# A transformer kernel's program order planned from other durations, and its normalisation on another engine

### What is the reference?

```python
def reference(x, ...):            # x: [8, 1024, 256] f32, 16 heads of 16
    x = x + attn0(layernorm(x), w_qkv, w_out)
    x = x + mumoe(layernorm(x), proj, C1, Win1, Wout1, C2, Win2, Wout2)
    x = x + attn1(layernorm(x), Wq_down, ..., Wv_up, Wc)
    x = x + moe(layernorm(x), Ws1, Ws2, W1, W2, Wr)

def layernorm(x):
    return (x - mean(x)) / sqrt(var(x) + 1e-5)

def attn(x):                      # attn0; attn1 builds q, k, v by two products each
    q, k, v = split(x @ w_qkv)    # and turns half of each head of q and k (rotary)
    att = einsum('bhqd,bhkd->bhqk', q, k) * 0.25
    att = softmax(where(causal, att, -inf), axis=-1)
    return einsum('bhqk,bhkd->bhqd', att, v) @ w_out

def mumoe(x):                     # a: entmax-1.5 of layernorm(x @ proj), 16 wide
    h = gelu((([x, 1] @ Win1) * (a @ C1)) @ Wout1.T)        # 1024 wide
    return (([h, 1] @ Win2) * (a @ C2)) @ Wout2.T

def moe(x):                       # routed part counts only where trunc(prob) > 0
    return relu(x @ Ws1)**2 @ Ws2 + routed(x, W1, W2, trunc(top2 softmax of x @ Wr))
```

### What does the change do?

The durations in the plan are replaced (TIMES, the terms in Plan, a separate model of the DMA queue in `transfer`), and waits that the kernel makes are put into the plan (values before their slot is free, loads before their slot is written out). The ranks of ready items change: late scores go from 5 to 4, transposed scores from 6 to 5, a pair of "pv" steps from 0 to 5.5, steps of a chain that are due from 4 to 6. A chain that is empty takes the steps of the next window at once (EARLY). LEAD, how far ahead the scores for the maxima are wanted, goes from 7 to 9 us of the plan. The normalisation moves from VectorE, (x - mean) * rstd, to ScalarE, x * rstd + shift; shift = -mean * rstd is one more small operation on GpSimd behind the inverse root, and -mean one more on VectorE. The mask product on TensorE (L1029) is as it was. The declarations of shift, minus and ln_root, and the function values_before, which only moves up in the file, are left out here.

```diff
 LAG = 2
-LEAD = 7.0
+LEAD = 9.0
 PACE = 0.9
...
             steps += [([("qk_", b, l, c, m, w)], "" if m or w else "+scratch"), ([("qk", b, l, c, m, w)], "")]
+    old = values_before(b, l, c)
+    if old:
+        steps.append(("after", ("pv", UNIT[old[0], old[1], NG - 1, old[2]], TT - 1)))
     for tp in range(TPC // 2):
...
 def loaded(b, c):
-    return [([("load", b, c)], ""), ([("stat", b, c)], "")]
+    n = NC * b + c - X_SLOTS
+    before = [("after", ("out", n // NC, n % NC))] if n >= 0 else []
+    return before + [([("load", b, c)], ""), ([("stat", b, c)], "")]
 TIMES = {
-    "load": (0.0, ("SP", 6.0)), "stat": (0.0, ("DVE", 2.3)), "rstd": (0.0, ("POOL", 1.0)), "norm": (0.0, ("DVE", 0.9)),
-    "xt": (0.5, ("ACT", 0.6)), "yt": (0.5, ("ACT", 0.6)), "qk_": (0.86,), "qk": (0.86, ("ACT", 0.9)),
-    "rot": (0.0, ("DVE", 1.6), ("POOL", 1.4)), "add": (0.0, ("DVE", 0.75)), "p0": (0.0, ("ACT", 0.6)),
-    "rest": (0.0, ("POOL", 1.25)), "p1": (0.0, ("ACT", 0.6)), "p2": (0.0, ("POOL", 1.25)),
-    "v_": (0.86,), "v": (0.86, ("ACT", 0.6)), "ao_": (0.86,), "ao": (0.86, ("DVE", 1.8)),
-    "logit_": (0.5,), "logit": (0.5, ("DVE", 1.2)), "epow": (0.0, ("POOL", 1.0)), "ent": (0.0, ("DVE", 1.2)),
-    "eroot": (0.0, ("POOL", 1.0)), "at": (0.5, ("ACT", 0.6)), "g": (0.86, ("ACT", 0.6)), "h1_": (0.86,),
-    "h1": (0.86, ("DVE", 0.75)), "hid": (0.86, ("ACT", 0.6)), "z": (0.86,), "fo": (0.9, ("DVE", 1.8)),
-    "keep": (0.0,), "route_": (0.5,), "route": (0.5, ("DVE", 0.9)), "up_": (0.86,), "up": (0.86, ("ACT", 0.6), ("DVE", 0.8)),
-    "gate": (0.0, ("ACT", 0.3), ("DVE", 1.3)), "down": (0.9, ("DVE", 0.7)), "out": (0.0,),
+    "load": (0.0, ("SP", 6.0)), "stat": (0.0, ("DVE", 2.2)), "rstd": (0.0, ("POOL", 1.35)), "norm": (0.0, ("ACT", 0.8)),
+    "xt": (0.44, ("ACT", 0.6)), "yt": (0.44, ("ACT", 0.6)), "qk_": (0.86,), "qk": (0.86, ("ACT", 0.9)),
+    "rot": (0.0, ("DVE", 1.5), ("POOL", 1.0)), "add": (0.0, ("DVE", 0.68)), "p0": (0.0, ("ACT", 0.63)),
+    "rest": (0.0, ("POOL", 1.16)), "p1": (0.0, ("ACT", 0.63)), "p2": (0.0, ("POOL", 1.16)),
+    "v_": (0.86,), "v": (0.86, ("ACT", 0.6)), "ao_": (0.86,), "ao": (0.86, ("DVE", 1.9)),
+    "logit_": (0.89,), "logit": (0.89, ("DVE", 1.7)), "epow": (0.0, ("POOL", 1.0)), "ent": (0.0, ("DVE", 1.6)),
+    "eroot": (0.0, ("POOL", 1.0)), "at": (0.44, ("ACT", 0.6)), "g": (1.05, ("ACT", 0.6)), "h1_": (0.86,),
+    "h1": (0.86, ("DVE", 0.75)), "hid": (0.86, ("ACT", 0.6)), "z": (0.86,), "fo": (0.86, ("DVE", 1.9)),
+    "keep": (0.0,), "route_": (0.89,), "route": (0.89, ("DVE", 1.1)), "up_": (0.86,), "up": (0.86, ("ACT", 0.6), ("DVE", 0.75)),
+    "gate": (0.0, ("ACT", 0.3), ("DVE", 1.6)), "down": (0.86, ("DVE", 0.7)), "out": (0.0,),
 }
+OVERLAP = {"ACT": 0.1, "DVE": 0.08, "POOL": 0.0, "SP": 0.0}
+SEEN = 0.06
 HOP = 0.2
...
     def on(self, engine, start, time):
-        self.busy[engine] = max(self.busy[engine], start) + time
-        return self.busy[engine] + HOP
+        begin = max(self.busy[engine], start)
+        self.busy[engine] = begin + time - OVERLAP[engine]
+        return begin + time + SEEN
+    def transfer(self, start, number, time):
+        begin = max(self.busy["SP"], start)
+        self.busy["SP"] = begin + 0.5 * number + 0.1
+        self.moving = max(self.moving, begin + 1.3) + time
+        return max(self.moving, begin + 1.5) + 0.3
     def head(self, n):
...
             if item[0] == "p2":
-                self.parts[item[1:]] = self.on("SP", time, 1.2) + 2.5
+                self.parts[item[1:]] = self.transfer(time, 3.6 if item[5] else 1, 2.2 if item[5] == 0 else 5.3)
             self.put(item, time)
...
             self.order.append(("ld", u))
-            self.loads[u] = self.on("SP", start, 6 * 0.6) + 3.0
+            self.loads[u] = self.transfer(start, 6, 7.9 if UNITS[u][3] else 5.3)
             self.next_load += 1
     def score(self):
...
         diagonal = BANK * p + width == P * (i + 1)
-        self.pe = max(self.pe, self.score_time()) + width / 2300 + (0.09 if diagonal else 0.02)
-        end = self.on("DVE", self.pe + HOP, 0.12 + width / 1000)
+        self.pe = max(self.pe, self.score_time()) + width / 2400 + (0.06 if diagonal else 0.003)
+        end = self.on("DVE", self.pe + HOP, 0.15 + width / 960)
         self.ring.append(end)
...
         self.put(("mt", u), end)
-        self.rows[u] = self.on("SP", end, 0.6) + 2.2
+        self.rows[u] = self.transfer(end, 1.4, 0.1)
     def scores_t_time(self, u, j, h):
...
     def scores_t(self, u, j, h):
...
         a, z = query_range(j, c)
-        self.pe = max(self.pe, self.scores_t_time(u, j, h)) + (z - a) / 2300
-        end = self.on("ACT", self.pe + HOP, 0.04 + (z - a) / 1000)
+        self.pe = max(self.pe, self.scores_t_time(u, j, h)) + (z - a) / 2400 + 0.003
+        end = self.on("ACT", self.pe + HOP, 0.17 + (z - a) / 1200)
         self.st.append(end)
...
         if j // TPC == c:
-            end = self.on("POOL", end, 0.32)
+            end = self.on("POOL", end, 0.29)
         self.steps[u, j] = end
...
     def weigh_pair(self):
-        self.weigh()
-        self.weigh()
-    def weigh(self):
+        self.weigh(False)
+        self.weigh(False)
+    def weigh(self, alone=True):
         u, j = self.held[0]
...
         a, z = query_range(j, UNITS[u][3])
-        self.pe = start + 4 * (z - a) / 2400 + 0.2
+        self.pe = start + 4 * (z - a) / 2400 + 0.02 + (0.2 if alone else 0.1)
         self.pvs.append(self.pe + HOP)
...
         total += DENSE * unit_work(u)
-    todo = windows()
+    todo = [list(window) for window in windows()]
     window_end = 0
...
     while main or todo or any(plan.chains) or plan.held or plan.outputs:
-        if todo and (not main or position >= window_end):
-            passes, *beside = todo.pop(0)
-            for n in range(2):
-                plan.chains[n] += beside[n]
-            for step in beside[1]:
-                if step[0] != "after" and step[0] and step[0][0][0] == "qk_" and step[1]:
-                    for w in range(2):
-                        plan.chains[2 + w] += splits(*step[0][0][1:4], w)
+        begin = todo and (not main or position >= window_end)
+        for n in range(2):
+            if todo and (begin or EARLY and not plan.chains[n]):
+                beside, todo[0][1 + n] = todo[0][1 + n], []
+                plan.chains[n] += beside
+                for step in beside:
+                    if step[0] != "after" and step[0] and step[0][0][0] == "qk_" and step[1]:
+                        for w in range(2):
+                            plan.chains[2 + w] += splits(*step[0][0][1:4], w)
+        if begin:
+            passes = todo.pop(0)[0]
             units = [UNIT[b, l, g, c] for b, l, c in passes for g in range(NG)]
...
         if pair is not None:
-            choices.append((pair, 0, plan.weigh_pair, ()))
+            choices.append((pair, RANK['pair'], plan.weigh_pair, ()))
         elif time is not None:
-            choices.append((time, 10, plan.weigh, ()))
+            choices.append((time, RANK['single'], plan.weigh, ()))
         if plan.waiting:
-            choices.append((max(plan.waiting[0][1], plan.ring_time()), 1, plan.max_rows, ()))
+            choices.append((max(plan.waiting[0][1], plan.ring_time()), RANK['mt'], plan.max_rows, ()))
         if plan.outputs:
-            choices.append((max(plan.outputs[0][1], plan.ring_time()), 2, plan.normalise, ()))
+            choices.append((max(plan.outputs[0][1], plan.ring_time()), RANK['nm'], plan.normalise, ()))
         for n in range(2, 4):
...
                 if time < NEVER:
-                    choices.append((time, 3 if burst else 4 if due else 8, "chain", (n,)))
+                    choices.append((time, RANK['burst'] if burst else RANK['due'] if due else RANK['chain'], "chain", (n,)))
         time = plan.score_time()
         if time is not None:
-            choices.append((time, 5 if late(plan.s_unit, len(plan.s_items)) > 0 else 7, plan.score, ()))
+            choices.append((time, RANK['late'] if late(plan.s_unit, len(plan.s_items)) > 0 else RANK['s'], plan.score, ()))
         if main and "gelu" not in plan.locks and position < window_end:
...
             if time is not None:
-                choices.append((time, 6, "st", main[0]))
+                choices.append((time, RANK['st'], "st", main[0]))
         if not choices:
...
     return order[:last + 1] + [("flag",)] + order[last + 1:]
+RANK = dict(mt=1, nm=2, burst=3, late=4, st=5, pair=5.5, due=6, s=7, chain=8, single=10)
+EARLY = True
 IDLE, FINISH = [], []
...
                 act.activation(turned[:, turned_slot(key), kd, :], pt, ACT.Copy).then_inc(read_out(item), 1)
+            normed = []
+            def normalised(n, b, c, a):
+                i, src = NC * n + c, x[:, x_slot(b, c)]
+                if a == 0:
+                    act.wait_ge(ln_rstd, LN["rstd", n, b, c] + 1)
+                    if normed:
+                        bk, k = PLACE["xt", *normed[-1], KD - 1]
```

(46 more changed lines are left out.)

### What did one profiled run look like?

How to read it: one execution, slowest core, us unless ns; L and a number is a source line. 1 busy time by engine, 2 the same in 40 slices (tenths; PEclk the granted TensorE clock), 3 DMA queues, 4 the chain that set the end, 5 groups by cost and what they waited for, 6 DMA issues and landing times.

```text
span 3422.5 us, 59720 instructions
## 1 busy us (share of the span) xinstructions
PE 3100.3 (91%) x19319; PEld 1476.2 (43%) x19319; DVE 2443.0 (71%) x6387; ACT 1927.9 (56%) x4092; POOL 1070.7 (31%) x2476
## 2 busy tenths in 40 slices
PE   5899899998999989999899898999989999899997
PEld 3444444444444444434444354444544445344443
DVE  4776686857777577866778567785777847777683
ACT  2456555565465655656556565556655566455654
POOL 2225421345123441324313243132521325213321
PEclk8999999999999999999999999999999999999998
DMA  5415232235222451234413243232442325322240
GB/s 153 105 47 123 65 74 53 65 92 129 50 46 76 107 119 34 58 80 108 102 39 90 56 105 91 56 76 64 108 94 46 81 63 126 66 61 60 57 98 14
DMA packets 241216, 268.54 MB, mean 78 GB/s; under 512 B 19568, under 2 KB 208912, under 8 KB 240912
## 3 DMA queue, kind: packets, MB, share of 16 engines
q1 hardware_dynamic: 240912, 264.66, 32.5%
HBM read 162.35 MB, written 100.66 MB: 77 GB/s over the span
## 4 chain that ended last, share of the span: by engine, by line
PE 60%; DVE 19%; ACT 7%; DMA 6%; issue 4%; SPq 3%; POOL 1%; ACTq 0%; POOLq 0%; DVEq 0%
PE ps L1064 12%; PE ps L1027 10%; PE ps L1047 10%; DVE mx L1573 10%; PE ps L1001 6%; PE ps L993 5%; ACT probs L1336 4%; DMA stk_k<-k 4%; PE ps L1136 3%; PE ps L1131 3%; PE ps L1029 2%; PE ps L1123 2%; PE ps L981 1%; PE ps L1101 1%; DMA stk_q<-mT 1%
## 5 line engine op out<-in xcount | busy, mean ns | idle before, releaser
L1573 DVE TENSOR_REDUCE mx<-ps 128x1 f32<-128x512 f32 (+3 forms) x3072 | 1533.0, 549 | 503.9 <-PE ps L1029 353.5
L1336 ACT ACTIVATE probs<-ps 128x512 f32<-128x512 f32 (+3 forms) x3072 | 1382.2, 491 | 840.9 <-PE ps L1047 820.2
L1490 POOL TENSOR_SCALAR_AFFINE_SELECT probs<-probs 128x128 f32<-128x128 f32 x2048 | 604.9, 305 | 1763.8 <-ACT probs L1336 1734.7
L1027 PE MATMUL ps<-stk_k,stk_q 112*128 112x512 bf16 (+3 forms) x3072 | 882.2, 332 | 124.5 <-DVE mx L1573 69.1
L1047 PE MATMUL ps<-stk_q,stk_k 115*128 115x512 bf16 (+3 forms) x3072 | 893.1, 334 | 78.3 <-ACT probs L1336 47.8
L1064 PE MATMUL ps<-probs,vaug 128*17 128x512 f32 (+3 forms) x6144 | 629.3, 501 | 12.6 <-ACT probs L1336 6.8
L1047 PEld LDWEIGHTS ps<-stk_q,stk_k 115*128 115x128 bf16 x3072 | 273.5, 99 | 604.1 <-ACT probs L1336 419.0
L1027 PEld LDWEIGHTS ps<-stk_k,stk_q 112*128 112x128 bf16 x3072 | 296.1, 98 | 505.9 <-issue 337.5
L1029 PE MATMUL ps<-mask_b,ident_b 128*128 128x128 bf16 x2048 | 440.2, 222 | 0.0
L993 PE MATMUL ps<-turned,wqkv 128*128 128x512 f32 x512 | 265.7, 619 | 3.4 <-ACT turned L1286 1.6
L1029 PEld LDWEIGHTS ps<-mask_b,ident_b 128*128 128x128 bf16 x2048 | 201.5, 98 | 124.8 <-issue 39.6
(11 more groups left out here) (145 smaller groups left out, 2646.2 us busy)
## 6 DMA issues: line engine op xcount, KB each, us to landing
k<-parts SPq DMA_DIRECT2D x128, 384.0 KB, 3.4
stk_q<-q SPq DMA_DIRECT2D x256, 192.0 KB, 4.1
stk_k<-k SPq DMA_DIRECT2D x128, 384.0 KB, 6.0
q<-parts SPq DMA_DIRECT2D x64, 384.0 KB, 2.9
stk_k<-k SPq DMA_DIRECT2D x128, 192.0 KB, 4.3
x<-in_L_attn_x SPq DMA_DIRECT2D x16, 512.0 KB, 4.2
k<-parts SPq DMA_DIRECT2D x64, 128.0 KB, 3.4
stk_q<-q SPq DMA_DIRECT2D x128, 64.0 KB, 6.7
```

The source lines that it names most:

```text
L1027: ins = pe.matmul(out, q, stk_k[0:ROWS_S, slot, h, BANK * p:BANK * p + width], start=True, stop=not diagonal)
L1336: act.activation(probs[:, step % PBUF, h, cols], st_bank[n % len(ST_BANKS)][:, cols], ACT.Exp, scale=SCALE)\
L1490: pool.affine_select(out=diag, in_=diag, compare_op=ALU.is_ge, fill=0.0, base=0, pattern=[[1, P]], channel_multiplier=-1).then_inc(p_ready, 1)
L1573: dve.tensor_reduce(mx[:, h, i - TPC * c, p:p + 1], s_bank[n % len(S_BANKS)][:, 0:dict(score_parts(i))[p]], AX.X, ALU.max).then_inc(s_drai ...
```

### How long did it take before?

| | before |
|---|---|
| median time | 3432.05 us |
| the profiled execution's own time | 3424.19 us |
| its span | 3422.5 us |
| granted TensorE clock, mean | 0.974 |
| TensorE matmuls, busy | 3100.3 us (91%), 19319 instructions |
| VectorE, busy | 2443.0 us (71%) |
| ScalarE, busy | 1927.9 us (56%) |
| GpSimd, busy | 1070.7 us (31%) |
| row maxima on VectorE (L1573) | 1533.0 us, 3072 instructions |
| exponentials on ScalarE (L1336) | 1382.2 us, 3072 instructions |
| transposed scores on TensorE (L1047) | 893.1 us, 3072 instructions |
| mask product on TensorE (L1029) | 440.2 us, 2048 instructions |

### What did the forecast say?

The prediction took TensorE to bound the kernel, busy 92% between 300 and 3300 us. Waits shortened by 85 us, less 15 us for new ones, made 70 us: 3432 - 70 = 3362 us, range 3295 to 3425 us.

### What happened to the run time?

New time over old: 0.9661, so faster.

The changed kernel takes 3313.41 us (median of four runs, 3312.83 to 3315.62) against 3429.62 us for the kernel before in the same series: a ratio of 0.9661, with a 95% interval of 0.9631 to 0.9691. That is 116 us less. The profiled execution took 3315.62 us, with a span of 3313.8 us.

The account below looks back on a forecast made before the run.

Parts of the forecast that it names:

- TensorE bounds the kernel: Between 300 and 3300 us TensorE is busy 2761.7 of 3000 us, 92%; the change can shorten idle time and some pipeline fill.
- 85 us of waits taken away, less 15 us for new ones, 70 us in all: TensorE's waits on stacks, maxima, exponentials and smaller ones shrink by 85 us; new waits give back 15 us, leaving 70 us.
- the stacks: TensorE's waits for stacks from DMA, 40.4 us in the middle of the run, were to lose 30 us.
- The maxima's banks: TensorE's waits for the banks that the maxima free, 65.3 us in the middle, were to lose 30 us.
- the exponentials: TensorE's waits for exponentials, 39.2 us in the middle of the run, were to lose 15 us.
- all other waits together: TensorE's smaller waits were to lose 10 us, while new waits, late roots holding up exponentials included, give back 15 us.
- Nothing for the busy time: The change takes no product from TensorE; some pipeline fill might shorten, but the sum holds no term for it.
- Early chains and the longer lead bring the stacks in time: Starting the next projections when a chain is empty, and lead 9 for 7, should take 30 of 40 us off stack waits.
- ScalarE has room for the normalisation: ScalarE's 1928 us busy plus some 100 us for the normalisation moved from VectorE stays under 60%.
- a late root would hold exponentials up a little: On ScalarE's in-order queue a late inverse root delays exponentials; counted within the 15 us given back.
- The way to a slower kernel: 256 normalisation instructions land badly between exponentials, costing TensorE 128 us with 50 us won: 3510 us; slower had chance 0.10.

### Why was the prediction right in its direction and range, and too small?

The main cause: the new order of the items, not the engine of the normalisation. With the new order and the normalisation left on VectorE the kernel took 3334.8 us, 97 us less than before; with the normalisation on ScalarE in the old order it took 3430.8 us, no change. On top of the new order the move to ScalarE is worth the other 21 us. Within the order the parts need each other. Taken out of the changed kernel, the ranks cost 76 us (3389.4 us), the model of the transfers 48 us (3361.8 us) and the early chains 46 us (3359.2 us); put alone into the kernel before, the ranks won 28 us and the transfer model 23 us. A part alone mostly moved waiting to another place: with the ranks alone TensorE waited 38.5 us more for the maxima.

Idle time below is TensorE with no matmul under way. A weight load (the stationary operand of a matmul) that waits for exponentials while the matmul ahead is still under way is no idle time in this sense, so these waits are given by themselves.

Point by point:

- TensorE bounds the kernel and the change can only shorten its idle time, plus some pipeline fill: right. Its matmuls are the same 19319, and idle time fell by 74 us (322.2 to 247.8 us).
- 85 us of waits taken away, less 15 us for new ones, 70 us in all: the idle time bears this sum out, 74 us over the run and 75 us in the middle (238 us between 300 and 3300 us before, 163 us between 300 and 3200 us after), but in part by luck, as the terms offset each other. In the middle the stacks gave 33 us where 30 us were forecast (40.4 to 7.6 us), which is right. The maxima's banks gave 12 us for 30 us (65.3 to 53.2 us), the exponentials 7 us for 15 us (39.2 to 32.0 us), and all other waits together 23 us, where 10 us less the 15 us given back were forecast; 12 us of the 23 us are the rows of maxima that come by DMA (15.8 to 4.2 us). TensorE's waits for the maxima lay anywhere between 55.8 and 124.1 us in the kernels that were run, shifted more than removed by the order.
- Nothing for the busy time: this is the step that made the forecast too small. Busy time fell by 34 us (3100.3 to 3066.0 us) though no product left. One source is the clock, the other is how closely matmuls follow on each other. An estimate of their shares, from the traces in windows of 2 us: busy time times the clock withheld in it adds up to 74 us before and 49 us after, so the clock gave at most some 25 us, if a matmul's time goes wholly with the clock. The remaining 9 us go with fewer weight loads that wait for exponentials (532.7 to 486.3 us). The second source can be the larger one: in the changed kernel with the old model of the transfers the same estimate gives 74 us of clock withheld, as before, and yet TensorE was busy for 3060.2 us only, 40 us less than before, with the weight loads' waits at 459.1 us. With the old ranks these waits rose to 588.7 us and busy time by 29 us, of which at most 11 us go to the clock by this estimate.
- Early chains and the longer lead bring the stacks in time: wrong. Without early chains TensorE waited 0.7 us for stacks, and with the lead back at 7 the kernel was 7 us faster and waited 3.3 us for transfers. It is the plan's model of the transfers, one shared channel with more time per stack: with the old model in the otherwise changed kernel those waits were 66.1 us, as many as before (65.6 us). In the kernel before this model alone brought them to 24.9 us and the new ranks alone to 34.8 us. The early chains pay elsewhere: without them the exponentials' waits of the weight loads rose by 63 us.
- The ranks were given no term of their own, and they are the largest part. With the old ranks TensorE waited 74.2 us for exponentials instead of 44.7 us, and ScalarE waited 807.9 us for transposed scores instead of 759.0 us. That it is the rank of the transposed scores, now ahead of the weighing of values and of due chain steps, that keeps ScalarE fed is the likely reading; the four ranks were only changed together.
- ScalarE has room for the normalisation, and a late root would hold exponentials up a little: right. It took 137.5 us there, not the 98 us that VectorE needed, and 40.8 us of waiting for GpSimd. ScalarE's busy time rose by 100 us to 2027.9 us, as forecast; that is 61% and not under 60% because the span got shorter. In the old order the move raised the weight loads' waits for exponentials by 11 us. The way to a slower kernel, with the normalisation between exponentials at the wrong moments, did not come: in the old order, with no regard to it, it cost nothing.

In sum: 74 us of idle time and 34 us of busy time are the 109 us between the two spans; the forecast had 70 and 0.

### What carries over to other kernels?

When a program order comes out of a plan, the waits that remain can tell which of its numbers are too low: here one resource, the transfers, was planned too short, and giving it a shared channel and more time per stack won 48 us, while finer durations of the engines won nothing where they were tried, with the old model of the transfers (3361.8 us with them, 3347.2 us without). Change priorities and durations together and measure each by leaving it out of the full set, since a part alone mostly shifts a wait (28 us won alone, 76 us lost when left out). Price a wait of TensorE by more than its idle time: look at the weight loads' waits and at the clock in the windows behind it.

### What was not expected of the hardware?

A TensorE wait of 3.71 us for a transfer was followed by over 3 us at half the clock with TensorE fully busy. The Trainium skill, "TensorE: Matmul & The Clock Gate", section "HAM oscillation — how this bites in real kernels", says that waits on DMA make the clock swing between its two rates; the trace agrees, with 0.50 in the window from 1250 to 1252 us behind that wait, and a mean clock of 0.972 with the old transfer model against 0.981. It need not be a transfer, or one long wait. The clock also fell at 423.4 us in the kernel before, behind four waits of 1.43, 0.37, 0.26 and 0.46 us for VectorE and ScalarE from 419.4 us on, and ahead of the next transfer's wait, which began at 423.7 us:

```profile
423.00:423.25 0.25, 0.00 (x0) 1.00 1.12 246
423.25:423.50 0.25, 0.12 (x1) 0.69 1.29 271
423.50:423.75 0.25, 0.17 (x1) 0.50 1.35 156
```

TensorE's busy time moved by 29 us between two kernels whose single matmuls add up to about the same time (7458 and 7459 us), so what a wait costs is in part the overlap that is lost behind it. A single matmul is long beside its columns: the mask product of 128 columns takes 219 ns in the median and 222 ns in the mean. The same page of the Trainium skill, section "Single matmul latency", gives (398 + N) / 2.4 ns at the full clock, 219 ns for 128 columns; the trace agrees.

ScalarE needs 594 ns for a 128x256 float32 block where VectorE needs 425 ns, so moving an operation off the busier engine was not free: 39.5 us more in all.
